# Graph attention on one core: TensorE's block numbers are loaded per chunk in place of per group

## The edit

TensorE's call that loads block numbers is made only in every eighth group, which is the first of a chunk, and asks for all 32 numbers of the chunk; a tile then takes its number from these by its place in the chunk. VectorE's loads are as they were.

```diff
+BG = 8
...
             def run_chunk(l):
                 def run(c, scores, soft, plan):
+                    blks = ()
                     for g, _, sums, _ in plan:
                         scores_of = (c, g - 1) if g > 0 and scores else (shift(c, -1), NG - 1) if g == 0 and soft else None
-                        if scores:
-                            blks = blocks_of(pe, l, c, g * GT, GT)
+                        if scores and g % BG == 0:
+                            blks = blocks_of(pe, l, c, g * GT, BG * GT)
                         for k in range(GT):
                             if scores:
-                                z_tile(l, c, g, k, blks[k])
+                                z_tile(l, c, g, k, blks[g % BG * GT + k])
```

## The computation

```python
def _gatv2(x, src, dst, Wl, bl, Wr, br, att, bias):
    n = x.shape[0]
    h, c = att.shape
    xl = (x @ Wl + bl).reshape(n, h, c)
    xr = (x @ Wr + br).reshape(n, h, c)
    e = jax.nn.leaky_relu(xl[src] + xr[dst], 0.2)
    s = jnp.einsum('ehc,hc->eh', e, att)
    m = jax.ops.segment_max(s, dst, num_segments=n)
    a = jnp.exp(s - m[dst])
    alpha = a / jax.ops.segment_sum(a, dst, num_segments=n)[dst]
    out = jax.ops.segment_sum(alpha[:, :, None] * xl[src], dst, num_segments=n)
    return out.reshape(n, h * c) + bias
...
x = _layernorm(x + _L0_gnn_ref(x, edge_index, batch0, ...), axis=-1)
```

## Baseline

| | |
|---|---|
| median of three runs | 5146.09 us (5141.59 to 5146.99) |
| the profiled execution: time, span | 5139.52 us, 5137.8 us |
| PE (TensorE matmuls) busy | 4566.8 us, 89% of the span, 43507 instructions |
| PEld (TensorE weight loads) busy | 3521.7 us, 69% |
| DVE (VectorE) busy | 3527.1 us, 69% |
| ACT (ScalarE) busy | 1346.6 us, 26% |
| POOL (GpSimd) busy | 3491.7 us, 68% |
| mean granted clock of TensorE | 0.912 |
| chain that ended last, by engine | PE 76%, POOL 7%, DMA 7%, DVE 5%, issue 4% |

### One profiled run, no edit

How to read it: one execution, slowest core, us unless ns; L and a number is a source line. 1 busy time by engine, 2 the same in 40 slices (tenths; PEclk the granted TensorE clock), 3 DMA queues, 4 the chain that set the end, 5 groups by cost and what they waited for, 6 DMA issues and landing times.

```text
span 5137.8 us, 134395 instructions
## 1 busy us (share of the span) xinstructions
PE 4566.8 (89%) x43507; PEld 3521.7 (69%) x43507; DVE 3527.1 (69%) x8385; ACT 1346.6 (26%) x4274; POOL 3491.7 (68%) x3708
## 2 busy tenths in 40 slices
PE   0799999999879999999987999999997688887884
PEld 0277777877547777777745777777775576666663
DVE  5357777777766777777775777777777355555556
ACT  0323333323232333333323323333332111112110
POOL 1577777777577777777757777777764777777771
PEclk9999999999989999999998999999997667777775
DMA  1254444444324444444423444444441333333331
GB/s 38 60 130 127 126 126 125 126 126 126 84 82 133 127 126 125 126 126 126 126 61 106 131 125 124 126 126 125 126 125 42 83 80 82 82 82 82 80 82 37
DMA packets 255131, 538.77 MB, mean 105 GB/s; under 512 B 76622, under 2 KB 107556, under 8 KB 254466
## 3 DMA queue, kind: packets, MB, share of 16 engines
q0 software_dynamic: 146880, 389.63, 29.5%
q1 hardware_dynamic: 107618, 140.55, 10.0%
HBM read 516.78 MB, written 13.98 MB: 103 GB/s over the span
## 4 chain that ended last, share of the span: by engine, by line
PE 76%; POOL 7%; DMA 7%; DVE 5%; issue 4%; SPq 0%; DVEq 0%; ACT 0%; POOLq 0%; ACTq 0%
PE ps_o L814 28%; PE ps_z L766 19%; PE ps_z L760 14%; PE ps_s L780 8%; DMA ring<-table,src_e 6%; POOL ring L542 6%; PE ps_o L863 1%; PE ps_m L794 1%; PE ps_s L784 1%; DVE acc L1163 1%; PE ps_s L863 1%; PE ps_m L863 1%; PE ps_z L851 1%; DVE ring L909 0%; PE ps_m L796 0%
## 5 line engine op out<-in xcount | busy, mean ns | idle before, releaser
L542 POOL DMA_INDIRECT ring<-table,src_e x3328 | 3190.4, 959 | 1193.0 <-issue 641.0
L814 PE MATMUL ps_o<-weighted,oh 128*128 128x264 f32 (+1 forms) x6656 | 2116.6, 405 | 42.2 <-DVE acc L1163 38.2
L1163 DVE TENSOR_TENSOR acc<-acc,ps_o 128x264 f32 (+1 forms) x3328 | 1241.5, 373 | 1174.7 <-PE ps_o L814 1122.5
L766 PE MATMUL ps_z<-oht,xr_parts 128*128 128x128 bf16 x17472 | 1725.0, 228 | 0.9
L638 ACT ACTIVATE relu_z<-ps_z 128x512 f32<-128x512 f32 x1456 | 866.5, 595 | 2830.6 <-PE ps_z L766 2810.6
L760 PE MATMUL ps_z<-ident,ring 128*128 128x128 f32 x5824 | 1314.2, 296 | 278.6 <-DMA ring<-table,src_e 272.0
L766 PEld LDWEIGHTS ps_z<-oht,xr_parts 128*128 x17472 | 1413.1, 103 | 122.3 <-issue 3.6
L760 PEld LDWEIGHTS ps_z<-ident,ring 128*128 128x128 f32 x5824 | 811.0, 153 | 668.1 <-DMA ring<-table,src_e 305.7
L814 PEld LDWEIGHTS ps_o<-weighted,oh 128*128 128x128 f32 x6656 | 1117.1, 210 | 121.0 <-DVE acc L1163 94.7
L1146 DVE TENSOR_TENSOR weighted<-ring,ps_p 128x1024 f32<-128x1024 f32 (+1 forms) x784 | 792.9, 1011 | 0.0
L1136 DVE TENSOR_TENSOR oh<-ps_p,loc_e 128x512 f32<-128x512 f32 x832 | 567.2, 682 | 37.3 <-ACT max_e L658 30.8
(11 more groups left out here) (229 smaller groups left out, 2352.2 us busy)
## 6 DMA issues: line engine op xcount, KB each, us to landing
locbc<-loc_rows SPq DMA_DIRECT2D x417, 256.0 KB
ring<-table,src_e POOLq DMA_INDIRECT x3328
ring<-table SPq DMA_DIRECT2D x3, 3250.0 KB, 13.5
table<-ring SPq DMA_DIRECT2D x36, 260.0 KB, 2.4
ring<-table SPq DMA_DIRECT2D x1, 1650.0 KB, 7.7
table<-ring SPq DMA_DIRECT2D x12, 132.0 KB, 2.0
acc<-in_x SPq DMA_DIRECT2D x2, 768.0 KB
ring<-key_rows SPq DMA_DIRECT2D x3, 416.0 KB
```

The source lines that it names most:

```text
L542: pool.indirect_dma_start(rows(l, x2, t, 1)[:, 0, :], None, table[l][:, :], bass.IndirectOffsetOnAxis(ap=src_e[:, local(l, c, CT, t):local ...
L766: ins = pe.matmul(zk[q], xr_parts[:, r, bass.ds(blk, 1), q * P:(q + 1) * P].rearrange("p b f -> p (b f)"), oht[:, g // 2 % 2, (g % 2 * GT ...
L814: pe.matmul(ps_o[:, k % 2, 0:WS[l]], oh[:, g % 2, k, :], weighted[:, g % 2, k, 0:WS[l]], start=True, stop=True).then_inc(summed, 1)
L1163: dve.tensor_tensor(a, a, ps_o[:, t % 2, 0:WS[l]], ALU.add).then_inc(flushed, 1)
```

## On the chip

The kernel now needs 9.3% more time.

The changed kernel takes 5623.18 us (median of eight runs, 5618.48 to 5626.48), the kernel before on the same chip 5141.72 us. The ratio is 1.0933, 95% interval 1.0921 to 1.0945: slower by 9.3%.

The account below looks back on a forecast made before the run. TensorE was taken to set the pace of the first three layers: 5.25 us more per chunk over 78 chunks (410 us) plus 117 us for the clock, 527 us on 5146, about 5670 us; range 5190 to 5760.

Parts of the forecast that it names:

- The load is paid per number.: TensorE's load from word 1 on costs 0.25 us per number, so 32 numbers cost 8.0 us in one piece.
- 0.75 us of a load is hidden.: In TensorE's sequencer, 0.75 us of a load hides behind matmuls already issued; 7.25 us of the 8.0 us are seen.
- Eight loads cost 2.0 us.: In the kernel before, about 0.25 us of each TensorE load is seen, so eight loads cost 2.0 us of a chunk.
- A pause lowers the clock, 1.5 us per chunk.: TensorE's pause also lowers its granted clock, estimated at 1.5 us per chunk, 117 us in all.
- The fourth layer pays nothing.: TensorE already waits 6.8 us of each 40 us chunk for gathers there; the pause mostly replaces that wait, no cost.
- A load that takes its aligned words four at a time: Milder case: aligned words inside TensorE's long load come four at a time; load about 3 us, kernel 5165 to 5290 us.
- A load at the same 1.0 us for any number: Strongest opposing case: 32 numbers cost nearly what four do; seven visible 0.25 us parts vanish per chunk, kernel 5010 us.

## Looking back

### Why the kernel became slower, and how the prediction fared

The main cause: TensorE's sequencer issues nothing while it loads registers, and the load of 32 numbers takes 7.55 us, as long as 7.5 of the 1.00 us loads that it replaces. Spread over a chunk, these loads were mostly hidden behind matmuls that had already been issued (they cost 1.7 us of a chunk in all); in one piece, 6.5 us of it are a pause of TensorE, and TensorE sets the pace of the first three layers. The change saves a number of calls but almost none of the time of loading. The load is that slow because of its address: the list lies behind one leading word, so each load begins one word (one int32) behind a multiple of four. With the same loads at the same place, but from a copy of the list that begins at word 0, the load took 2.13 us and the kernel 5114 us in place of 5623 us.

The prediction was 5670 us, range 5190 to 5760; it came to 5623 us, and its steps can be judged one by one.

| per chunk, first three layers | predicted, us | measured, us |
|---|---|---|
| load of 32 numbers | 8.0 | 7.55 |
| of it hidden | 0.75 | 1.1 |
| seen as a pause | 7.25 | 6.45 |
| saved: the eight loads of before | 2.0 | 1.7 |
| lost by the tiles behind the pause (lower clock) | 1.5 | 2.1 |
| net | 6.75 | 6.5 |

- "The load is paid per number." It held, at 0.234 us in place of 0.25 us: with 4, 16 and 32 numbers from word 1, TensorE's load took 1.00, 3.81 and 7.55 us, which is 0.234 us per number and 0.07 us besides. The Trainium skill, page "Runtime: NRT & Kernel Launch", section "Instruction fetch mechanics", says of the register loads that the runtime puts in that one costs about 200 ns per register even in bulk; TensorE's three loads come near that, with 234 ns. From word 0 the measurement differs from it: four numbers took 0.33 us and 32 took 2.13 us, so 0.26 us for each further four. VectorE's load of 0.76 us, which the prediction took for three numbers from word 1, was that: it comes at the start of the second, third and fourth layer, where the program asks for three. From the same partition VectorE took 0.34 us for four numbers from a multiple of four, so the price goes with the word, and not with the other partition in which TensorE's copy also lies.
- "0.75 us of a load is hidden." Too small. In the loads of 7.55, 3.81 and 2.13 us, 1.1 us each do not show as a pause. The visible rest of a 1.00 us load, taken as 0.25 us, is no idle time: most of it lies in the six matmuls that add the destination rows, 0.73 us where other tiles take 0.50 us. That the sequencer comes out of the load with nothing issued ahead would explain it, but no run separates that.
- "Eight loads cost 2.0 us." Measured 1.7 us: with loads of 0.33 us in place of 1.00 us a chunk fell from 42.9 to 41.2 us. The two tiles that the prediction compared differ by 0.32 us (1.37 and 1.05 us), which would make 2.6 us of eight loads; it took 0.25 us and gave no reason. Not every group pays: the tile behind the load is 0.30 to 0.33 us longer in groups 0 and 4 to 7 of a chunk, and 0 to 0.14 us in groups 1 to 3, on average 0.21 us.
- "A pause lowers the clock, 1.5 us per chunk." The mechanism was right, the size too small. The granted clock was 1.00 up to the pause and 0.50 in the 5.9 us of work behind it, the lower of the two levels, 1.2 in place of 2.4 GHz. A tile took 2.08 us there and 1.05 us elsewhere. On average the tiles behind the pause lose 2.1 us of a chunk. The Trainium skill, page "TensorE: Matmul & The Clock Gate", section "What's actually happening", has an idle TensorE at half clock and a busy one at full clock; the two levels measured here, 0.50 and 1.00, agree with it, and the return to 1.00 came only behind those 5.9 us of work. Up to 0.4 us of the 2.1 us may not be the clock's: behind a pause of 1.0 us (the 2.13 us load) a tile took 0.39 us longer though the clock stayed at 1.00.
- "The fourth layer pays nothing." Right: its chunk took 40.02 us before and 40.04 us after. TensorE waits there for GpSimd's gathers, and its wait for them fell from 101.5 to 37.7 us in 600 us of that layer while 93.0 us of waiting for the load came in.

The two milder outcomes that the prediction held possible did not come about. A load that takes its aligned words four at a time, though it begins one word behind a multiple of four, was priced at about 3 us; 28 of the 32 words could have been taken so, but the load took 7.55 us, 32 times 0.234 us and 0.07 us. A load at the same 1.0 us for any number would have made the kernel 5010 us; no load of any run is of that kind. The kernel with four-number loads from word 0 also took 5010 us, but because each of its loads is short enough (0.33 us) that nothing of it shows.

The mechanism was right, but the closeness of the sum is in part luck. The terms erred in both directions, so that the net of 6.75 us lies closer to 6.5 us than most of them do. One part no term held: at a layer's beginning TensorE waits for gathers anyway, so its first two chunks lose only 2.3 us each on average. The other chunks lose 6.9 us, the sum of the measured terms; the mean over a layer is 6.5 us.

What stays open: why a load from word 1 goes word by word. The runs show that the first word's place decides it for the whole call, at a multiple of four words and at one word behind it; other beginnings were not tried.

### What to carry to other kernels

Before loads of registers are gathered into fewer calls, look at what one call takes and whether it grows with the number; here 32 numbers took 7.5 times as long as four (6.4 times from word 0), and one long block of the sequencer costs more than many short ones that hide behind matmuls already issued. That holds for quick loads too: from word 0, one load of 2.13 us per chunk made 5114 us, eight loads of 0.33 us made 5010 us. A pause also costs what the tiles behind it lose at the lower clock (here 2.1 us after 6.5 us). The cheap repair was the address: with a list that begins at word 0, four numbers load in 0.33 us in place of 1.00 us, and the kernel with its loads per group took 5010 us in place of 5141 us.

### What the runs showed of the hardware

- The place of a load's first word sets its price: four numbers took TensorE 0.33 us from a multiple of four words and 1.00 us from one word behind it, 32 numbers 2.13 and 7.55 us. The first word decides for all 32, aligned ones among them.
- Pauses of 1.0 us, one per chunk, left the granted clock at 1.00 over 400 us; with pauses of 2.7 us a stretch of 4.4 us behind one had 0.68, with pauses of 6.4 us a stretch of 5.9 us had 0.50.
- Eight loads of 1.00 us in a row start 1.06 us apart, so cutting one load of 32 into eight made the kernel slower still, 5725 us.
